# Attention weights times values as 64-by-64 squares, with each tile's sums in two PSUM banks

**Trace summary.** The page is one execution under the profiler, slowest core; times in us unless marked ns, Lnnn a source line. Parts: engine busy times, 40 slices in busy tenths (PEclk is TensorE's granted clock), DMA queues, the critical chain, the costliest instruction groups (busy, mean ns, idle before and its releaser), DMA issues.

```text
span 397.2 us, 8298 instructions; the slowest of 8 cores (389.7 to 397.2 us)
## 1 busy us (share of the span) xinstructions
PE 348.3 (88%) x3472; PEld 297.7 (75%) x3472; DVE 256.6 (65%) x568; ACT 169.9 (43%) x285; POOL 135.0 (34%) x170
## 2 busy tenths in 40 slices
PE   1799899987994799999958999899999978989975
PEld 1578678876894579788757988888889766877864
DVE  3727845799441834415973997986688948784285
ACT  4462344265422545264415047332642251655343
POOL 2121250391020510100850153412169255453481
PEclk9999899998999899999997999999999989999999
DMA  7865000000038371000000000040000000000102
GB/s 223 238 188 173 0 2 2 2 2 2 2 104 133 130 291 69 0 2 2 0 2 0 2 0 2 2 179 2 2 0 2 2 0 0 2 2 22 41 23 79
DMA packets 7668, 19.14 MB, mean 48 GB/s; under 512 B 1744, under 2 KB 3664, under 8 KB 7632
## 3 DMA queue, kind: packets, MB, share of 16 engines
q1 hardware_dynamic: 7632, 18.63, 15.8%
HBM read 17.05 MB, written 1.57 MB: 47 GB/s over the span
## 4 chain that ended last, share of the span: by engine, by line
PE 55%; DVE 17%; ACT 8%; DMA 7%; POOL 6%; issue 4%; SPq 1%; DVEq 0%; POOLq 0%
PE banks L64 43%; DMA w_raw<-in_L_gnn_Wo 4%; DMA l_ln_b<-in_L_gnn_ln_b 3%; DVE l_vX L695 2%; PE banks L939 2%; PE banks L956 2%; PE banks L2454 2%; POOL l_act_rows L1358 2%; PE banks L2372 1%; POOL l_act_rows L1360 1%; DVE l_mx L680 1%; PE banks L1739 1%; DVE l_s_b L674 1%; PE banks L2384 1%; PE banks L1714 1%
## 5 line engine op out<-in xcount | busy, mean ns | idle before, releaser
L64 PE MATMUL banks<-w_hi,hT_hi 128*128 128x384 f32 x144 | 51.2, 356 | 6.0 <-DVE l_lin L1524 5.9
L64 PE MATMUL banks<-hT_hi,w_hi 128*128 128x512 f32 x108 | 45.8, 424 | 7.2 <-DVE hT_lo L647 5.0
L64 PE MATMUL banks<-w_hi,hT_lo 128*128 128x384 f32 x144 | 49.0, 340 | 0.0
L64 PE MATMUL banks<-w_lo,hT_hi 128*128 128x384 f32 x144 | 48.9, 339 | 0.0
L64 PE MATMUL banks<-hT_hi,w_lo 128*128 128x512 f32 x108 | 44.0, 407 | 0.0
L64 PE MATMUL banks<-hT_lo,w_hi 128*128 128x512 f32 x108 | 44.0, 407 | 0.0
L64 PE MATMUL banks<-w_hi,l_hT_hi 128*128 128x384 f32 x96 | 34.6, 361 | 3.8 <-DVE l_lin L1524 3.8
L281 POOL TENSOR_TENSOR l_s_d<-l_s_b,l_mx 128x768 f32<-128x768 f32 x16 | 23.5, 1478 | 35.5 <-DVE l_mx L680 32.8
L64 PEld LDWEIGHTS banks<-w_hi,hT_hi 128*128 128x128 f32 x144 | 27.3, 190 | 9.0 <-DVE l_lin L1524 6.8
L64 PE MATMUL banks<-w_lo,l_hT_hi 128*128 128x384 f32 x96 | 33.4, 348 | 0.0
L64 PE MATMUL banks<-w_hi,l_hT_lo 128*128 128x384 f32 x96 | 33.3, 347 | 0.0
(11 more groups left out here) (223 smaller groups left out, 807.6 us busy)
## 6 DMA issues: line engine op xcount, KB each, us to landing
out_x<-x SPq DMA_DIRECT2D x8, 192.0 KB, 1.9
w_raw<-in_L_gnn_Wq SPq DMA_DIRECT2D x2, 576.0 KB, 5.4
w_raw<-in_L_gnn_Wk SPq DMA_DIRECT2D x2, 576.0 KB, 6.5
w_raw<-in_L_gnn_Wv SPq DMA_DIRECT2D x2, 576.0 KB, 9.0
w_raw<-in_L_gnn_W_left SPq DMA_DIRECT2D x2, 576.0 KB, 6.3
w_raw<-in_L_gnn_W_right SPq DMA_DIRECT2D x2, 576.0 KB, 7.9
w_raw<-in_L_gnn_W_lin SPq DMA_DIRECT2D x2, 576.0 KB, 9.4
w_raw<-in_L_gnn_Wl SPq DMA_DIRECT2D x2, 576.0 KB, 6.3
```

The lines of the kernel that those rows point to most:

```text
L64: last = nc.tensor.matmul(out, lhs[a](c), rhs[b](c), start=(m == 0), stop=(m == n - 1))
```

**Timings so far.**

| what | before |
|---|---|
| median of 3 runs | 397.73 us (396.39 to 398.81) |
| profiled execution | span 397.2 us on the slowest core, 389.7 us on the fastest |
| TensorE, matmuls | 348.3 us busy, 88% |
| VectorE | 256.6 us, 65% |
| ScalarE | 169.9 us, 43% |
| GpSimd | 135.0 us, 34% |
| chain that ended last | TensorE 55%, VectorE 17%, ScalarE 8%, DMA 7%, GpSimd 6% |
| matmuls of `weigh` (line 956) in that chain | 2% |

**Reference program.**

```python
q = (x @ Wq.T).reshape(B, N, NUM_HEADS, HEAD)
k = (x @ Wk.T).reshape(B, N, NUM_HEADS, HEAD)
v = (x @ Wv.T + bv).reshape(B, N, NUM_HEADS, HEAD)
a = jnp.einsum('bnhd,bmhd->bhnm', q, k) * SCALE + encoding_bias[:, None, :, :]
pad_mask = jnp.all(a == 0, axis=-1)
a = jnp.where(pad_mask[..., None], -jnp.inf, a)
a = jax.nn.softmax(a, axis=-1)
a = jnp.nan_to_num(a)
o = jnp.einsum('bhnm,bmhd->bnhd', a, v).reshape(B, N, HIDDEN)
return o @ Wo.T + bo
```

**Modification.**

`vX` loses its zeros and the second half of its columns: for each key it holds the values of the one head whose keys lie in that half of the partitions, and a one. `weigh` becomes one 64 by 64 by 33 matmul for each head and graph, twice as many as before. The sums of even and odd heads go to two different banks, so a tile takes two banks (4 and 5 for even tiles, 6 and 7 for odd ones). The transposes of a group's last tile, which also write banks 6 and 7, wait for the output rows of the group's second tile.

```diff
--- before.py
+++ after.py
@@ -121,9 +121,9 @@
     s_d = sb("s_d", [P, 2, HEADS, NODES])
     e_x = sb("e_x", [P, 2, HEADS * NODES])
     eT = sb("eT", [P, 2, PAIRS, P])
-    vX_shape = dict(t=TILES, g=2, a=PAIRS, b=2, d=HD + 1)
+    vX_shape = dict(t=TILES, g=2, a=PAIRS, d=HD + 1)
     vX_flat = sb("vX", [P, prod(vX_shape.values())])[:] if proj else raw[:].rearrange("p s c d -> p (s c d)")[:, 0:prod(vX_shape.values())]
-    vX = vX_flat.rearrange("p (t g a b d) -> p t g a b d", **vX_shape)
+    vX = vX_flat.rearrange("p (t g a d) -> p t g a d", **vX_shape)
     o_rows = sb("o_rows", [P, TILES if proj else 2, D])
     y_rows = sb("y_rows", [P, 2, D]) if proj else o_rows
     oT_hi = sb("oT_hi", [P, TILES, KC, P], F32R) if proj else None
@@ -149,9 +149,9 @@
     psP = banks[:, 2:4, :]
     psS = banks[:, 4:8, :]
     S_cols = KC * NODES
-    psO, psX = banks[:, 4:6, :], banks[:, 6:8, :]
+    psX = banks[:, 6:8, :]
     S_all = [psS[:, :, x * S_cols:(x + 1) * S_cols].rearrange("p r (c n) -> p r c n", c=KC) for x in range(2)]
-    O_all = psO[:, :, 0:HEADS * (HD + 1)].rearrange("p x (h d) -> p x h d", h=HEADS)
+    O_all = psS.rearrange("p (x b) n -> p x b n", x=2)[:, :, :, 0:PAIRS * (HD + 1)].rearrange("p x b (a d) -> p x b a d", a=PAIRS)
 
     def hT_sums(i, t):
 
@@ -302,11 +302,7 @@
             first_roots(1)
         roots(1)
         pool.wait_ge(rstd_set, 2 + halves)
-        for b in range(2):
-            keys_b = slice(NODES * b, NODES * (b + 1))
-            nc.gpsimd.memset(vX[keys_b, :, :, :, 1 - b, :], 0.0).then_inc(zeroed, 1)
-            nc.gpsimd.memset(vX[keys_b, :, :, :, b, HD:HD + 1], 1.0).then_inc(zeroed, 1)
-            pool.wait_ge(zeroed, 2 * b + 3)
+        nc.gpsimd.memset(vX[:, :, :, :, HD:HD + 1], 1.0).then_inc(zeroed, 1)
         pool.wait_ge(consts, consts_loaded)
 
         def projected_group(i):
@@ -423,7 +419,7 @@
             for g in range(2):
                 for b in range(2):
                     src = v_sums(i, t)[NODES * g:NODES * (g + 1), 0:D].rearrange("p (a b d) -> p a b d", b=2, d=HD)
-                    ins = nc.scalar.activation(vX[NODES * b:NODES * (b + 1), t, g, :, b, 0:HD], src[:, :, b, :], ACT.Copy)
+                    ins = nc.scalar.activation(vX[NODES * b:NODES * (b + 1), t, g, :, 0:HD], src[:, :, b, :], ACT.Copy)
             ins.then_inc(v_set, 1)
 
         def eT_copy(i, t):
@@ -692,9 +688,9 @@
                     src = v_sums(i, t)[NODES * g:NODES * (g + 1), 0:D].rearrange("p (a b d) -> p a b d", b=2, d=HD)
                     if proj:
                         bias = bv[part, :].rearrange("p (a b d) -> p a b d", b=2, d=HD)[:, :, b, :]
-                        ins = nc.vector.tensor_tensor(vX[part, t, g, :, b, 0:HD], src[:, :, b, :], bias, ALU.add)
+                        ins = nc.vector.tensor_tensor(vX[part, t, g, :, 0:HD], src[:, :, b, :], bias, ALU.add)
                     else:
-                        ins = nc.vector.tensor_scalar(vX[part, t, g, :, b, 0:HD], src[:, :, b, :], 1.0, None, ALU.mult)
+                        ins = nc.vector.tensor_scalar(vX[part, t, g, :, 0:HD], src[:, :, b, :], 1.0, None, ALU.mult)
             ins.then_inc(v_set, 1)
 
         def row_output(i, t):
@@ -707,12 +703,13 @@
             elif not (i == 0 and t < 2):
                 dve.wait_ge(y_set, i * TILES + t - 1)
             dve.wait_ge(o_done, i * TILES + t + 1)
-            step.done(nc.vector.reciprocal(rs[:, x], O_all[:, x, :, HD]))
+            by_side = rs[:, x].rearrange("p (a b) -> p b a", b=2)
+            step.done(nc.vector.reciprocal(by_side, O_all[:, x, :, :, HD]))
             if proj:
                 step.done(nc.vector.scalar_tensor_tensor(rs[:, x], most[:, x], 0.0, rs[:, x], ALU.not_equal, ALU.mult))
-            out = o_rows[:, t if proj else x].rearrange("p (h d) -> p h d", d=HD)
-            nc.vector.tensor_tensor(out, O_all[:, x, :, 0:HD],
-                                    rs[:, x].rearrange("p (h n) -> p h n", n=1).broadcast_to([P, HEADS, HD]),
+            out = o_rows[:, t if proj else x].rearrange("p (a b d) -> p b a d", b=2, d=HD)
+            nc.vector.tensor_tensor(out, O_all[:, x, :, :, 0:HD],
+                                    rs[:, x].rearrange("p (a b n) -> p b a n", b=2, n=1).broadcast_to([P, 2, PAIRS, HD]),
                                     ALU.mult).then_inc(o_set, 1)
 
         def oT_parts(i, p):
@@ -935,6 +932,8 @@
         def exp_transposes(i, t):
 
             pe.wait_ge(e_set, i * TILES + t + 1)
+            if t == TILES - 1:
+                pe.wait_ge(o_set, i * TILES + 2)
             for a in range(PAIRS):
                 ins = nc.tensor.transpose(P_all(t)[:, a * P:(a + 1) * P], e_x[:, t % 2, a * P:(a + 1) * P], ident[:])
             ins.then_inc(eT_done, 1)
@@ -946,15 +945,16 @@
             wait_apart(v_set, i * TILES + t + 1)
             wait_apart(eT_set, i * TILES + t + 1)
             if i == 0 and t == 0:
-                wait_apart(zeroed, 5)
+                wait_apart(zeroed, 2)
             if t >= 2:
                 wait_apart(o_set, i * TILES + t - 1)
             for a in range(PAIRS):
-                pair = slice(2 * a * (HD + 1), 2 * (a + 1) * (HD + 1))
-                for g in range(2):
-                    rows = slice(NODES * g, NODES * (g + 1))
-                    ins = nc.tensor.matmul(psO[rows, x, pair], eT[:, x, a, rows],
-                                           vX[:, t, g, a].rearrange("p b d -> p (b d)"), start=True, stop=True)
+                for b in range(2):
+                    keys_b = slice(NODES * b, NODES * (b + 1))
+                    for g in range(2):
+                        rows = slice(NODES * g, NODES * (g + 1))
+                        ins = nc.tensor.matmul(O_all[rows, x, b, a, :], eT[keys_b, x, a, rows], vX[keys_b, t, g, a, :],
+                                               start=True, stop=True)
             ins.then_inc(o_done, 1)
 
         def out_transposes(i, p):
```

**Effect.** The kernel now needs 1.3% more time.

The changed kernel took 403.56 us, the median of four runs; the kernel before took 397.86 us beside it. The ratio is 1.0134 (95% interval 1.0099 to 1.0170), by which it is about 5.3 us slower. The profiled execution took 404.18 us, with spans of 394.3 to 401.4 us on its cores.

The account below looks back on a forecast made before the run. The prediction took TensorE to bound both attention layers in their middle part, where values are weighed. Its sum was 397.7 - 2.3 + 3.0 = 398.4 us, put at 398.8 as not all the saving need reach the end; range 396.3 to 401.6.

Parts of the forecast that it names:

- some 3.0 us later: First layer's second group: held transposes wait for tile 1's output rows, so the next layer's first product starts 3.0 us later.
- The estimate from half-clock durations: After tile 1's output rows: 1.3 us held transposes, 0.9 to first copy, 1.6 ScalarE's copies, 0.5 last low part.
- some 0.4 us: Stretch up to the next layer's first product: the rest overlaps a little better, taking some 0.4 us off the delay.
- The saving of 2.3 us: Weighing the values, both attention layers: 0.29 us less a tile, about eight of 16 tiles on the path, 2.3 us less.
- the pace of the scores: Weighing on TensorE: 48 new instructions a tile at the scores' 13 ns each, 0.64 us in place of 0.93.
- the likeliest case: Around the new wait: held transposes at half clock, the next layer's first product at full clock; forecast 398.8 us.
- its slow case: After the longer gap, half clock lasts into the first products, 1.8 us more, and squares run no faster than blocks: 402 us.
- GpSimd's memsets and VectorE's reads: Zero memsets leave GpSimd with nothing waiting for them; VectorE reads the same element numbers in another order: nothing from either.

**Why the prediction was wrong.**

**The main cause is the new wait in the first layer's second group.** The squares put odd tiles' sums where the last tile's transposed exponentials go, so these transposes must wait for the output rows of the group's second tile, and the transposes of the next layer's rows stand behind them in TensorE's order. TensorE idled 4.73 us there, and the next layer's first large product came 3.6 us later. With this wait alone added to the old blocks the kernel took 402.87 us, ratio 1.0086 to the kernel before, which took 398.95 us beside it; with the squares kept and the held transposes moved behind the work they had blocked, the ratio was 0.9992. The changed kernel's ratio was 1.0134: the part beyond the wait alone goes with that first product, which ran at the lower clock on six of eight cores where squares and wait stood together, on none with the wait alone, and on one with the squares where the wait held nothing up.

**The prediction named this wait and its place rightly, and made it somewhat too small.** It said that the first product of the next layer would start some 3.0 us later. On average over the cores it started 7.62 us after the output rows in place of 3.99, 3.6 us later. The estimate from half-clock durations was close, with 1.3 us for the held transposes where the chain gave 1.51. What the prediction took off again, some 0.4 us because the rest of the stretch would overlap better, did not come: from the end of the first transposes' low parts to the product the chain has 3.27 us in both kernels.

**The saving of 2.3 us was the step that failed.** The prediction gave the squares the pace of the scores, 13 ns an instruction or 0.64 us a tile, because both are small squares. From the tile's first instruction to the next product's in the timeline of the kernel after, 48 squares took 0.83 us, 17.3 ns each, where 24 blocks took 0.86 us, 36 ns each, in the timeline before.
**The low clock reached further than the likeliest case had it.** The prediction counted half clock for the held transposes and full clock for the first product, and kept the product at half clock, 1.8 us more, for its slow case. In the changed kernel that case came about on six of eight cores: 3.45 us on average in place of 2.25. In the chain of the slowest core it took 4.17 us in place of 2.34; the granted clock there was 0.50 from 91.1 us on and still 0.52 in the product. That the half clock lasts into the product, as the prediction put it, holds for three of the six only. On the other three the clock was back at 1.00 through the last tile's squares and fell to one half again as the product began, after 1.16 us of idle time. The Trainium skill says in "TensorE: Matmul & The Clock Gate", Part 1, that "the default state is throttled, and activity releases the throttle"; the traces agree as far as the clock on the slowest core was 1.00 before the gap, 0.50 after it, and 1.00 again once the first product was done. With the wait alone and the old blocks it was back at 1.00 4.0 to 6.1 us after the output rows and stayed there through the first product, on all cores in that execution, although idle times of 0.8 to 1.1 us stood before that product too. Between the two kernels TensorE's work in that stretch differs in the squares alone, but why the clock comes back later or falls again with them was not settled. With nine matmuls put into the gap (401.86 us, ratio 1.0076) the held transposes ran at full clock on six cores; there the clock fell later, 5.4 to 7.0 us after the output rows, and the first product ran slow on the same six.

**The sum.** Where the prediction had 2.3 us off and 3.0 us on, the measured parts, by this one stretch, are +3.6 us to the start of the first product and +1.2 us in it, 4.8 us of the 5.3, and a saving too small to see. In the last layer, where part of the saving was expected, the stretch from the scores to the end grew by 0.31 us on average, within its scatter. Hence 403.56 us, outside the range of 396.3 to 401.6. The slow case had both the pace and the slow product; its terms add up to 402.5 us (397.7 + 3.0 + 1.8; the prediction wrote 402), and the range ended below it.

**GpSimd's memsets and VectorE's reads, counted as nothing: right.** GpSimd was busy 6.3 us less on the page and nothing moved with it; VectorE's output rows took 0.56 us as before, reading from two banks.

**What to carry to other kernels.**

When a change takes more of a shared buffer, look first for the instruction that now has to wait for it, and then for what stands behind that instruction in its engine's fixed order: here a wait cost 3 to 5 us only because unrelated transposes stood behind it, and moving six transposes a few lines down took the cost away. Price small matmuls by a row of the trace with the same number of rows in the array, not by any small shape: removing zeros from an operand gains nothing where the number of instructions doubles and each takes half the time. And after a gap like this one in TensorE's work, allow for the lower clock in what follows, the first large product included, even where the clock has come back in between.

**What the runs showed of the hardware that was not expected.**

- Halving both the keys and the columns of an f32 matmul halved the time of an instruction to 17.3 ns from 36 ns, and no more, although only a quarter of the products is left in each instruction.
- The low clock after a gap was not bought off by work inside the gap: with nine matmuls in it the held transposes ran in 0.85 us instead of 1.51 on six cores, and the first product, 6.5 us after the rows, took 3.5 to 4.0 us on the same six cores, although no idle time after the held transposes was longer than 1.2 us.
- The same wait with the same 4.7 us gap was followed by a first product at full clock on eight of eight cores with blocks, and on two of eight with squares; one execution each.
- A clock that had come back did not stay: on three cores of the changed kernel it was at 1.00 during the last tile's squares and at one half again in the first product, after 1.16 us of idle time.
